# A graph kernel's edge pass: deviation split into two halves, three tiny GpSimd operations fewer per chunk, loads and orders moved

**Profile.** How to read it: one execution, slowest core, us unless ns; L and a number is a source line. 1 busy time by engine, 2 the same in 40 slices (tenths; PEclk the granted TensorE clock), 3 DMA queues, 4 the chain that set the end, 5 groups by cost and what they waited for, 6 DMA issues and landing times.

```text
span 1452.9 us, 33937 instructions
## 1 busy us (share of the span) xinstructions
PE 1377.7 (95%) x8207; PEld 1155.7 (80%) x8207; DVE 1267.3 (87%) x4128; ACT 1136.8 (78%) x2760; POOL 1095.8 (75%) x1281
## 2 busy tenths in 40 slices
PE   3699999999999995999999999999999999999994
PEld 2599999999999994688888877788888877788883
DVE  4899999999999993888898888888888888888881
ACT  1699999999999993777777777777777777777772
POOL 0777777777777776678888888888888888888832
PEclk9799999999999998999999999999999999999997
DMA  2355555555555555434444444444444444444400
GB/s 83 133 204 203 206 204 203 202 202 204 203 204 202 210 184 177 134 115 123 132 118 121 119 123 120 124 124 130 140 122 125 124 124 124 125 126 129 123 23 15
DMA packets 128442, 210.96 MB, mean 145 GB/s; under 512 B 19710, under 2 KB 66041, under 8 KB 128394
## 3 DMA queue, kind: packets, MB, share of 16 engines
q1 hardware_dynamic: 106442, 162.88, 34.5%
q0 software_dynamic: 21952, 47.55, 10.8%
HBM read 123.96 MB, written 90.27 MB: 147 GB/s over the span
## 4 chain that ended last, share of the span: by engine, by line
POOL 39%; PE 37%; issue 19%; DVE 2%; DMA 1%; SPq 1%; ACT 0%; POOLq 0%; DVEq 0%
PE bank L547 13%; POOL y L456 13%; POOL rows L418 12%; POOL hs L418 10%; PE bank L556 6%; POOL pause_go L410 5%; PE bank L566 3%; PE bank L568 3%; PE bank L567 3%; PE bank L530 3%; PE bank L538 3%; DMA b_post_col<-in_L_gnn_b_post 1%; DMA table<-rows 0%; PE bank L487 0%; PE bank L588 0%
## 5 line engine op out<-in xcount | busy, mean ns | idle before, releaser
L418 POOL DMA_INDIRECT rows<-table,index x196 | 216.0, 1102 | 60.8 <-issue 60.8
L456 POOL DMA_INDIRECT y<-nout,index x196 | 208.8, 1065 | 46.5 <-issue 46.3
L581 PE MATMUL bank<-comb_lo,agg_hi 128*128 128x384 f32 x588 | 229.7, 391 | 1.4 <-ACT bank L863 1.2
L418 POOL DMA_INDIRECT hs<-table,index x196 | 191.5, 977 | 34.2 <-issue 24.8
L385 POOL TENSOR_TENSOR runs<-rows,b_all 128x512 f32<-128x512 f32 x98 | 126.0, 1286 | 112.4 <-DVE rows L1062 112.4
L547 PE MATMUL bank<-w_sb,nut 128*128 128x128 f32 x1568 | 200.7, 281 | 0.7 <-ACT nut L780 0.7
L547 PEld LDWEIGHTS bank<-w_sb,nut 128*128 128x128 f32 x1568 | 182.7, 192 | 19.0 <-issue 10.4
L585 PE MATMUL bank<-comb_hi,agg_lo 128*128 128x384 f32 x588 | 197.6, 336 | 0.1
L582 PE MATMUL bank<-comb_hi,agg_hi 128*128 128x384 f32 x588 | 197.7, 336 | 0.0
L762 ACT ACTIVATE nh<-rows,nms,nrs 128x128 f32<-128x128 f32 x392 | 161.8, 483 | 0.9 <-DVE nms L1035 0.3
L588 PE MATMUL bank<-comb_sd,agg_sd 128*128 128x384 f32 x392 | 157.9, 484 | 0.0
(11 more groups left out here) (174 smaller groups left out, 3794.2 us busy)
## 6 DMA issues: line engine op xcount, KB each, us to landing
table<-rows SPq DMA_DIRECT2D x98, 512.0 KB, 3.4
nx<-in_x SPq DMA_DIRECT2D x98, 256.0 KB, 2.8
y<-nout SPq DMA_DIRECT2D x98, 256.0 KB, 2.0
inv<-inv_row SPq DMA_DIRECT2D x49, 256.0 KB, 4.9
keepm<-keepm_row SPq DMA_DIRECT2D x49, 256.0 KB, 5.7
attr<-in_edge_attr SPq DMA_DIRECT2D x48, 256.0 KB
keep<-keep_row SPq DMA_DIRECT2D x49, 128.0 KB, 3.7
reset<-reset_row SPq DMA_DIRECT2D x49, 128.0 KB, 4.4
```

The lines of the kernel that those rows point to most:

```text
L418: pool.indirect_dma_start(out=to[:, s, j, :], out_offset=None, in_=of, in_offset=bass.IndirectOffsetOnAxis(ap=column(which, c, j), axis=0) ...
L456: pool.indirect_dma_start(out=out, out_offset=bass.IndirectOffsetOnAxis(ap=column(2, c, j), axis=0), in_=eout[:, c % 2, j, :], in_offset=None,
L581: pe.matmul(acc[:, 0:SCALERS * P], hi, w_lo, start=False, stop=False, skip_group_check=True)
```

**Timings so far.**

| what | before |
|---|---|
| median of three runs | 1456.8 us (1455.87 to 1459.47) |
| profiled execution, its own time / span | 1454.69 / 1452.9 us |
| busy over the span: TensorE, VectorE, ScalarE, GpSimd | 95%, 87%, 78%, 75% |
| granted TensorE clock, 1000 to 1400 us | 1.00 |
| record of a `layer0` product at line 581 / at line 582, mean | 391 / 336 ns |
| GpSimd's wait for the mixed rows (line 1156), 600 to 1378 us | 10.8 us, 11 times, longest 4.9 |
| VectorE's waits, 980 to 1400 us: for ScalarE's high parts / for TensorE's deviation product / for `nh2t` | 11.5 / 11.0 / 8.6 us |

**Reference program.**

```python
h = relu(layernorm(x))
m = concat([h[dst], h[src]]) @ W_pre.T + b_pre          # one message per edge
mx, mn = segment_max(m, dst), segment_min(m, dst)       # 0 where a node has no edge
mean = segment_sum(m, dst) / deg_c
var = segment_sum(m * m, dst) / deg_c - mean * mean
std = sqrt(relu(var) + 1e-5)
agg = concat([mx, mn, mean, std])
scaled = concat([agg, agg * log_deg, agg / log_deg])
x = x + (concat([h, scaled]) @ W_post.T + b_post) @ W_lin.T + b_lin
h = relu(layernorm(x))
agg = segment_sum(edge_attr, dst) / max(counts, 1)
x = x + relu(concat([h, agg]) @ W1 + b1) @ W2 + b2
```

**Patch.** The deviation becomes a fourth high and low pair: ScalarE takes the root in place, then makes the high part; VectorE makes the low part; TensorE runs three float32r products where it ran one float32 product. GpSimd's list keeps three of its six one-column additions a chunk. The first four sets of masks are loaded in node steps 90 to 93, and within an edge step the attribute rows are issued ahead of the masks. TensorE, ScalarE and VectorE do their parts of an edge step in another order. `comb_lo` and `comb_hi` gain a fourth block.

```diff
-    pause_go = sb("pause_go", [P, 6])
+    pause_go = sb("pause_go", [P, 3])
...
-    agg_hi = sb("agg_hi", [P, 2, AGGS - 1, CHUNK], F32R)
-    agg_lo = sb("agg_lo", [P, 2, AGGS - 1, CHUNK], F32R)
-    agg_sd = sb("agg_sd", [P, 2, CHUNK])
+    agg_hi = sb("agg_hi", [P, 2, AGGS, CHUNK], F32R)
+    agg_lo = sb("agg_lo", [P, 2, AGGS, CHUNK], F32R)
... sync, node_step
+                first = N_LOOP + N_LOOPS * NU
+                if first <= k < first + 4:
+                    if k == first:
+                        sp.wait_ge(r, 80)
+                    load_masks(k - first, 0)
... gpsimd, gather and scatter
                 gather_tile(c, 0)
+                gather_tile(c, 1)
                 go(1, c, None, 0)
-                gather_tile(c, 1)
-                go(2, c, None, 0)
                 gather_tile(c, 2)
-                go(3, c, None, 0)
                 gather_tile(c, 3)
...
-                go(4, c, "e_out", c + 1)
+                go(2, c, "e_out", c + 1)
                 for j in range(TILES):
-                    if j == 2:
-                        go(5, c, None, 0)
... tensor, layer0
-                for a in (MX, MN, ME):
+                for a in (MX, MN, ME, SD):
...
-                if j == 0:
-                    pe.wait_ge(sem("e_std"), c + 1 + EU * i)
-                pe.matmul(acc[:, 0:SCALERS * P], agg_sd[:, c % 2, cols], comb_sd[:].rearrange("p s f -> p (s f)"),
-                          start=False, stop=True, skip_group_check=True).then_inc(sem("e_layer0"), 1)
... tensor, edge_step (guards left out)
-  layer0 0, turn_attr, turn_sender, layer0 1, turn_receiver, turn_normed, layer0 2, hidden 0, hidden 1, messages, layer0 3, outputs
+  turn_attr, turn_sender, turn_receiver, layer0 0, layer0 1, messages, turn_normed, layer0 2, hidden 0, hidden 1, layer0 3, outputs
... scalar, deviation
-                if c >= 2:
-                    act.wait_ge(sem("e_layer0"), TILES * (c - 1) + TILES * EU * i)
-                act.activation(agg_sd[:, c % 2, :], var[:], ACT.Sqrt, bias=eps_col[:]).then_inc(sem("e_std"), 1)
+                act.activation(var[:], var[:], ACT.Sqrt, bias=eps_col[:]).then_inc(sem("e_std"), 1)
... scalar, edge_step: with the new order
+                    high_part(SD, "e_std", var[:], k + 1, i)
... vector, edge_step (guards left out)
-  scan_sum, outputs, scan_squares, factors, copy_factors, square_mean, mix 0, message_mean, mix 1, normed_low, scan_min, scan_max, mix 2, scan_attr, variance, low ME, low MN, low MX, mix 3, negative_mean
+  scan_max, scan_squares, scan_sum, outputs, factors, message_mean, mix 0, square_mean, scan_min, variance, normed_low, mix 1, low MX, scan_attr, mix 2, copy_factors, low MN, low ME, mix 3, negative_mean, low SD
```

More of the change, by code:

```diff
@@ L93, in build @@
     comb_x = sb("comb_x", [P, P])
-    comb_hi = sb("comb_hi", [P, AGGS - 1, SCALERS, P], F32R)
-    comb_lo = sb("comb_lo", [P, AGGS - 1, SCALERS, P], F32R)
+    comb_hi = sb("comb_hi", [P, AGGS, SCALERS, P], F32R)
+    comb_lo = sb("comb_lo", [P, AGGS, SCALERS, P], F32R)
     comb_sd = sb("comb_sd", [P, SCALERS, P])
@@ L286, in _, with load_masks @@
             r = sem("rows_out")
+            def load_masks(c, i):
+                s = c % 4
+                m = sem(f"e_masks_in{s}")
+                for dst_sb, row in ((keep, keep_row), (reset, reset_row), (lift, lift_row), (inv, inv_row),
+                                    (keepm, keepm_row)):
+                    sp.dma_start(dst_sb[:, s, :],
+                                 row[bass.ds(c * CHUNK + i * (EU * CHUNK), CHUNK)]
+                                 .rearrange("(a w) -> a w", a=1).to_broadcast([P, CHUNK])).then_inc(m, 16)
             def node_step(k, i):
@@ L325, in edge_step @@
             def edge_step(k, i):
[L326 to L343, removed]
                 c = k + 2
@@ L361, in edge_step @@
                                      edge_attr[base + full * P:E, :]).then_inc(a, 16)
+                c = k + 4
+                if edge(c) and c >= 4:
+                    s = c % 4
+                    sp.wait_ge(sem("e_max"), c - 3 + EU * i)
+                    sp.wait_ge(sem("e_min"), c - 3 + EU * i)
+                    sp.wait_ge(sem("e_mean_b"), c - 3 + EU * i)
+                    sp.wait_ge(sem("e_sq_mean"), c - 3 + EU * i)
+                    sp.wait_ge(sem("e_attr_run"), c - 3 + EU * i)
+                    load_masks(c, i)
             run_passes(sp, node_step, edge_step)
@@ L584, in layer0 @@
                         pe.wait_ge(sem(f"e_lo{a}"), c + 1 + EU * i)
-                    pe.matmul(acc[:, 0:SCALERS * P], lo, w_hi, start=False, stop=False, skip_group_check=True)
-                if j == 0:
-                    pe.wait_ge(sem("e_std"), c + 1 + EU * i)
-                pe.matmul(acc[:, 0:SCALERS * P], agg_sd[:, c % 2, cols], comb_sd[:].rearrange("p s f -> p (s f)"),
-                          start=False, stop=True, skip_group_check=True).then_inc(sem("e_layer0"), 1)
+                    mm = pe.matmul(acc[:, 0:SCALERS * P], lo, w_hi, start=False, stop=(a == SD), skip_group_check=True)
+                mm.then_inc(sem("e_layer0"), 1)
             def open_sums():
@@ L690, in edge_step @@
                 if have:
-                    layer0(k, 0, i)
                     turn_attr(k, i)
@@ L694, in edge_step @@
                     turn_sender(k + 2, i)
+                    turn_receiver(k + 2, i)
                 if have:
+                    layer0(k, 0, i)
                     layer0(k, 1, i)
                 if edge(k + 2):
-                    turn_receiver(k + 2, i)
+                    messages(k + 2, i)
                 if behind:
@@ L705, in edge_step @@
                     hidden(1, 1, k - 1, i)
-                if edge(k + 2):
-                    messages(k + 2, i)
                 if have:
@@ L724, in _ @@
             for s, a, block_psum in comb_blocks:
-                to = comb_sd[:, s, :] if a == SD else comb_hi[:, a, s, :]
-                last = act.activation(to, block_psum, ACT.Copy)
+                last = act.activation(comb_hi[:, a, s, :], block_psum, ACT.Copy)
+                if a == SD:
+                    last = act.activation(comb_sd[:, s, :], block_psum, ACT.Copy)
             last.then_inc(sem("comb_copied"), 1)
@@ L891, in edge_step @@
                     seed(0, 0, i)
+                if ahead:
+                    scale_attr(k + 1, i)
+                if behind:
+                    squares(k - 1, i)
                 if have:
@@ L894, in edge_step @@
                 if behind:
-                    squares(k - 1, i)
                     spread(k - 1, i)
                 if edge(k + 2):
+                    receiver_turned(k + 2, i)
                     sender_turned(k + 2, i)
@@ L902, in edge_step @@
                     seed(k, 2, i)
+                if ahead:
+                    mean_squared(k + 1, i)
                 if behind:
@@ L906, in edge_step @@
                     high_part(ME, "e_mean_b", mean_b[:], k + 1, i)
-                    scale_attr(k + 1, i)
-                if edge(k + 2):
-                    receiver_turned(k + 2, i)
+                    high_part(MX, "e_max", run_max[:, (k + 1) % 2, :], k + 1, i)
+                    variance_pos(k + 1, i)
+                    high_part(MN, "e_min", run_min[:, (k + 1) % 2, :], k + 1, i)
+                    deviation(k + 1, i)
                 if behind:
                     hidden(0, 7, k - 1, i)
-                if ahead:
-                    mean_squared(k + 1, i)
                 if have:
                     seed(k, 3, i)
+                if ahead:
+                    high_part(SD, "e_std", var[:], k + 1, i)
                 if behind:
                     out_bias(k - 1, i)
+                if edge(k + 2):
+                    message_squared(k + 2, i)
+                if behind:
                     hidden(1, 1, k - 1, i)
                 if ahead:
-                    high_part(MX, "e_max", run_max[:, (k + 1) % 2, :], k + 1, i)
-                    high_part(MN, "e_min", run_min[:, (k + 1) % 2, :], k + 1, i)
-                    variance_pos(k + 1, i)
                     if k >= 0:
                         seed(k + 1, 0, i)
-                    deviation(k + 1, i)
-                if edge(k + 2):
-                    message_squared(k + 2, i)
             run_passes(act, node_step, edge_step)
@@ L1106, in _ @@
             for s, a, block_psum in comb_blocks:
-                if a != SD:
-                    last = dve.tensor_tensor(comb_lo[:, a, s, :], block_psum, comb_hi[:, a, s, :], ALU.subtract)
+                last = dve.tensor_tensor(comb_lo[:, a, s, :], block_psum, comb_hi[:, a, s, :], ALU.subtract)
             last.then_inc(sem("comb_lo_out"), 1)
@@ L1268, in square_mean @@
                 if c >= 1:
-                    dve.wait_ge(sem("e_std"), c + EU * i)
+                    dve.wait_ge(sem(f"e_hi{SD}"), c + EU * i)
+                    dve.wait_ge(sem(f"e_lo{SD}"), c + EU * i)
```

(26 more changed lines are left out.)

**After the run.** Run time stayed within half a per cent, down by 0.16%.

The changed kernel takes 1454.61 us (1452.69 to 1460.33), the kernel before 1457.23 us beside it: ratio 0.9984, 95% interval 0.9976 to 0.9991. That is 2.6 us less where 18 were forecast. The profiled execution took 1452.69 us, its span is 1450.9 us.

The account below looks back on a forecast made before the run. TensorE was taken to bound the edge step at 17.27 us; afterwards floors of 16.6 (TensorE), 16.5 (VectorE) and 16.7 (GpSimd) give 16.85. That is 0.4 less over some 47 steps, 18 us: 1438 us, range 1424 to 1456.

Parts of the forecast that it names:

- VectorE's floor: Edge pass: one more low part, 0.69 us, makes VectorE 16.1 busy; with 0.4 of handshakes its step is at least about 16.5.
- TensorE's new step: Edge pass: 17.27 us less about 0.5 for float32r deviation products, plus 0.2 for the new order, about 16.6.
- GpSimd's floor of 16.7: Edge pass: GpSimd's own step of about 17.1 us less perhaps 0.4 for three fewer additions.
- one strong way to the slow side: Edge pass: VectorE delays the next chunk's first tile, or GpSimd's DMA issues lengthen; step 17.4, about 1465 us; slower 0.14.
- the earlier masks: Mask loads moved earlier, with the attribute rows: next to nothing gained, since no wait for them shows.

**Why the prediction was wrong.**

The prediction said that TensorE sets the steady edge step (17.27 us) and would need 16.6 after the change, that VectorE's floor is 16.5 and GpSimd's 16.7, and that the step would come to 16.85: 1438 us. Measured: 1454.61 us, at the slow end of the range of 1424 to 1456. Of the forecast gain of 18 us only 2.6 came, and those from a place that the sum had left out.

**The main cause.** After the change GpSimd's list sets the step at 17.29 us, where TensorE would need 16.71. The list is that long because VectorE operations with both operands in SBUF hold up the indirect DMAs and additions that GpSimd begins while they run, and VectorE's added low part of the deviation makes the difference. With that one operation left out the kernel took 1426.8 us. With one operand of all eight such operations of a chunk read from PSUM, other values but the same work, it took 1427.75 us, and every indirect DMA 1.03 us or less, against up to 1.94. With one of the twelve indirect DMAs a chunk left out it took 1427.6.

**Right in the main: TensorE.** It was the limit before: the kernel before with one scatter fewer took 1456.66 us, no change, and GpSimd waited 1.05 us a step, against 0.04. TensorE's new step was forecast at 16.6 and is 16.71 wherever nothing holds it up, 0.52 us less than 17.23. Over 45 steps that would have been 23 us. The three runs above show it: they are 29 to 30 us below the kernel before, with the earlier start included.

**Wrong: the step of the sum that failed is GpSimd's floor of 16.7.** It was reckoned as the old 17.1 less 0.4 for three fewer additions, as if the list had a length of its own and VectorE's added low part cost GpSimd nothing. The old list was 17.19 us, a trifle more than read. Without the low part it is 16.64, so the other parts of the change took off 0.55, near the forecast. With the low part it is 17.24: the term put at nothing is 0.60 us a step, more than TensorE gained. The price of the low part was counted once, as 0.69 us of VectorE's time, and not a second time, as 0.6 us of GpSimd's. The rows show the same from another side: three fewer additions took 0.73 us off a step and 0.25 of it came back as issue gaps, while the twelve DMAs grew by 12 x 0.044 = 0.53: 0.05 more in all. The DMAs that begin within a VectorE operation with two SBUF operands rose from 162 to 244 of 542.

Open is how the low part does it. Only 0.09 us a step of the lengthening falls on DMAs and additions that begin while it runs; the rest falls on meetings with the seven other such operations, which come at other places against the DMAs than in the run without it. What the new order of VectorE's work does on its own was not tried either.

**A rival that came near, for another reason.** The prediction named as one strong way to the slow side, with a step of 17.4 us, that GpSimd's DMA issues might lengthen without the additions between them. They did lengthen, from 1.055 to 1.099 us in the mean, and the step came to 17.29. But the missing additions weren't the reason: with all six put back the mean stayed at 1.100, the steady step grew by 0.61 us and the kernel took 1483.97 us.

**Right: VectorE's floor does not bind.** With VectorE's work at full length and only an operand's place and values changed, the step is 16.71.

**Wrong: the earlier masks "bring next to nothing".** They brought 4 to 5 us: with the first masks loaded as before the changed kernel took 1459.38 us, slightly above the kernel before. No engine waited for masks, that is true. But mask loads stood in one queue with the last stores of the table, five of them right ahead of the last one, and the first gather waits for those stores. The last store landed 6.71 us after its issue, against 2.6 after the change, and GpSimd sat idle for 7.59 us, which the trace of the kernel before shows. Without the masks' move the change would have been no gain at all.

**What to carry to other kernels.**

Where GpSimd issues indirect DMAs, its list has no fixed length: before adding a VectorE operation with both operands in SBUF, ask what GpSimd will begin while it runs and what it shifts, and read one of the operands from PSUM if the value is there. When the limiting engine is made faster by 0.5 us, look first for the engine whose own list is nearly as long, and count its issue gaps, not its busy share: GpSimd was 75% busy and had 0.04 us of slack a step. A transfer that nobody waits for can still delay the one behind it in its queue.

**What the runs showed of the hardware.**

- An indirect DMA of 128 rows occupies GpSimd for 0.94 to 1.03 us, with 0.30 us of issue gap to the next one. It lengthens to as much as 1.94 us when it begins while VectorE works on two SBUF operands, and not when VectorE begins second. VectorE's operations keep their lengths beside it: 0.67 us for `var - mean_b2`, with and without a DMA running.
- A one-column addition on GpSimd takes 0.20 us in quiet and up to 1.22 us beside such an operation. Between two DMAs it replaces a gap of 0.30 by 0.20 + 0.15, yet three of them cost 0.61 us a step.
- A float32r product of 128 x 384 starts 0.17 us after the one before it, and a plain float32 one holds TensorE for 0.64 us, so three of the first (0.53 us) undercut one of the second by 0.11 us.
